# Attention softmax: four heads of sixteen with direct exponentials and accumulated sums

### What does this kernel compute?

```python
def _L0_xattn_ref(queries, keys, values, Wq, bq, Wk, bk, Wv, bv, Wo, bo):
    # queries (16, 64, 256), keys = values = context (16, 1601, 256); H, D = 16, 16
    q = (queries @ Wq + bq).reshape(N, L, H, D)
    k = (keys @ Wk + bk).reshape(N, S, H, D)
    v = (values @ Wv + bv).reshape(N, S, H, D)
    sm = jnp.einsum('nlhd,nshd->nlhs', q, k) / math.sqrt(D)
    sm = jax.nn.softmax(sm, axis=1)
    attn = jnp.einsum('nlhs,nshd->nlhd', sm, v).reshape(N, L, H * D)
    return attn @ Wo + bo
```

### What does the change do?

The number of direct heads goes from 3 to 4, and each direct head's exponential also gives its sum over the 64 queries as an accumulator output, written straight into `z`. GpSimd's two additions and VectorE's reduction then cover the other 12 heads. `z` is kept twice, one for each parity of the pair, and ScalarE waits for the reciprocals of two pairs before it writes there.

```diff
--- before.py
+++ after.py
@@ -41,7 +41,7 @@
 NK = KD * NCH
 RAW = 3
 SLOTS = 8
-DIRECT = 3
+DIRECT = 4
 
 
 DI, NS, NH, HD = 512, 64, 8, 64
@@ -434,9 +434,9 @@
         qbd = [sbuf(f"qbd{b}", [P, KD, HG, L]) for b in range(2)]
         prob = sbuf("prob", [P, SLOTS, H, L])
         mx = sbuf("mx", [P, 2, H])
-        half = sbuf("half", [P, H, L // 2])
-        quarter = sbuf("quarter", [P, 2, 2, H, L // 4])
-        z = sbuf("z", [P, 2, H])
+        half = sbuf("half", [P, H - DIRECT, L // 2])
+        quarter = sbuf("quarter", [P, 2, 2, H - DIRECT, L // 4])
+        z = sbuf("z", [P, 2, 2, H])
         rz = sbuf("rz", [P, 2, H])
         vn = sbuf("vn", [P, SLOTS // 2, 2, D])
         otmp = sbuf("otmp", [P, KD, HQ, L])
@@ -567,8 +567,8 @@
                 pool.wait_ge(exp_ready, g + 1)
                 if g:
                     pool.wait_ge(quarter_ready, g)
-                pool.tensor_tensor(half[0:rows, :, :], prob[0:rows, g % SLOTS, :, 0:L // 2],
-                                   prob[0:rows, g % SLOTS, :, L // 2:L], ALU.add).then_inc(half_ready, 1)
+                pool.tensor_tensor(half[0:rows, :, :], prob[0:rows, g % SLOTS, 0:H - DIRECT, 0:L // 2],
+                                   prob[0:rows, g % SLOTS, 0:H - DIRECT, L // 2:L], ALU.add).then_inc(half_ready, 1)
                 pool.wait_ge(half_ready, g + 1)
                 if g // 2 >= 2:
                     pool.wait_ge(z_ready, g // 2 - 1)
@@ -598,9 +598,12 @@
                 n, t, rows = tile(g)
                 act.wait_ge(sub_ready, g + 1)
                 part = ps_s[g % 2][0:rows, :, :].rearrange("p c (h l) -> p (c h) l", h=HC)
+                if g // 2 >= 2:
+                    act.wait_ge(rz_ready, 2 * (g // 2) - 2)
                 for h in range(H - DIRECT, H):
                     ins = nc.scalar.activation(prob[0:rows, g % SLOTS, h, :], part[:, h, :], ACT.Exp,
-                                               bias=mx[0:rows, g % 2, h:h + 1])
+                                               bias=mx[0:rows, g % 2, h:h + 1],
+                                               accum_out=z[0:rows, g // 2 % 2, g % 2, h:h + 1])
                 ins.then_inc(direct_done, 1)
                 rest = prob[0:rows, g % SLOTS, 0:H - DIRECT, :]
                 nc.scalar.activation(rest, rest, ACT.Exp).then_inc(exp_ready, 1)
@@ -719,11 +722,11 @@
             def scale_values(p):
 
                 dve.wait_ge(quarter_ready, 2 * p + 2)
-                nc.vector.tensor_reduce(z[:, :, :], quarter[:, p % 2, :, :, :], AX_X, ALU.add).then_inc(z_ready, 1)
+                nc.vector.tensor_reduce(z[:, p % 2, :, 0:H - DIRECT], quarter[:, p % 2, :, :, :], AX_X, ALU.add).then_inc(z_ready, 1)
                 dve.wait_ge(z_ready, p + 1)
                 for e in range(2):
                     nc.vector.reciprocal(rz[:, e, :].rearrange("p (c j h) -> p j c h", c=KD, h=HG),
-                                         z[:, e, :].rearrange("p (j c h) -> p j c h", c=KD, h=HG)).then_inc(rz_ready, 1)
+                                         z[:, p % 2, e, :].rearrange("p (j c h) -> p j c h", c=KD, h=HG)).then_inc(rz_ready, 1)
                 dve.wait_ge(rz_ready, 2 * p + 2)
                 dve.wait_ge(v_product, p + 1)
                 if p >= SLOTS // 2:
```

### What did one profiled run look like?

How to read it: one execution, slowest core, us unless ns; L and a number is a source line. 1 busy time by engine, 2 the same in 40 slices (tenths; PEclk the granted TensorE clock), 3 DMA queues, 4 the chain that set the end, 5 groups by cost and what they waited for, 6 DMA issues and landing times. The chain is left out here.

```text
span 1589.9 us, 33589 instructions
## 1 busy us (share of the span) xinstructions
PE 1357.1 (85%) x12662; PEld 1019.1 (64%) x12662; DVE 1343.8 (85%) x1703; ACT 1054.0 (66%) x2455; POOL 1004.6 (63%) x844
## 2 busy tenths in 40 slices
PE   5999999999999999977666766766766879999995
PEld 4788888888888888764333333333333657888884
DVE  4899999999999999986699999999999533666664
ACT  3666666666666666526699899899899223655652
POOL 1888888888888888646266667667666260344441
PEclk9999999999999999999799999999999989999998
DMA  4214121111111110006562200200000024788984
GB/s 122 58 51 123 43 81 48 36 44 41 45 36 43 43 43 23 1 13 161 126 103 41 38 9 1 46 1 1 1 1 1 1 106 164 273 300 310 311 303 148
DMA packets 106859, 132.90 MB, mean 84 GB/s; under 512 B 43274, under 2 KB 97617, under 8 KB 103256
## 3 DMA queue, kind: packets, MB, share of 16 engines
q1 hardware_dynamic: 96872, 61.58, 16.2%
q0 software_dynamic: 9840, 69.35, 12.1%
HBM read 110.45 MB, written 14.47 MB: 79 GB/s over the span
## 5 line engine op out<-in xcount | busy, mean ns | idle before, releaser
L570 POOL TENSOR_TENSOR half<-prob 128x512 f32<-128x512 f32 (+1 forms) x208 | 267.0, 1283 | 104.8 <-ACT prob L606 103.2
L602 ACT ACTIVATE prob<-ps_s,mx 128x64 f32<-128x64 f32 (+1 forms) x624 | 152.1, 323 | 235.6 <-DVE prob L715 235.6
L1365 DVE TENSOR_TENSOR state<-ps_u,state 128x1024 f32<-128x1024 f32 x252 | 296.7, 1219 | 4.3
L710 DVE TENSOR_REDUCE mx<-ps_s 128x16 f32<-128x1024 f32 (+1 forms) x208 | 253.0, 1216 | 10.5 <-PE ps_s L643 6.6
L1324 PE MATMUL ps_y<-state,cz 128*32 128x256 f32 x2048 | 247.6, 384 | 2.1 <-DVE state L1365 1.1
L1251 ACT ACTIVATE ps_a<-A,dt 128x256 f32<-128x256 f32 x504 | 210.4, 463 | 37.5 <-DVE state L1360 37.4
L643 PE MATMUL ps_s<-qbd,kT 64*128 64x256 f32 (+1 forms) x1664 | 215.9, 394 | 19.1 <-ACT prob L602 13.4
L715 DVE TENSOR_TENSOR prob<-ps_s,mx 128x832 f32<-128x832 f32 (+1 forms) x208 | 213.0, 1024 | 7.1
L1235 POOL TENSOR_TENSOR state<-direct,state 128x1024 f32<-128x1024 f32 x64 | 151.7, 2370 | 86.6 <-PE ps_y L1324 86.6
L1306 PE MATMUL ps_u<-x_rows,b_diag 48*128 48x256 bf16 x1024 | 78.7, 273 | 140.0 <-DVE state L1365 134.7
L606 ACT ACTIVATE prob<-prob 128x832 f32<-128x832 f32 (+1 forms) x208 | 190.8, 917 | 0.0
(11 more groups left out here) (263 smaller groups left out, 3148.9 us busy)
## 6 DMA issues: line engine op xcount, KB each, us to landing
raw<-in_ctxT_dram SPq DMA_DIRECT2D x80, 268.0 KB, 2.8
x_rows<-ssm_x SPq DMA_DIRECT2D x96, 64.0 KB
raw<-in_ctxT_dram SPq DMA_DIRECT2D x16, 261.0 KB, 2.8
b_diag<-blank SPq DMA_DIRECT2D x2, 2048.0 KB, 9.0
slot_rows<-blank SPq DMA_DIRECT2D x1, 3469.5 KB, 17.4
xg<-slot_rows SPq DMA_DIRECT2D x27, 128.0 KB
ssm_x<-xp SPq DMA_DIRECT2D x6, 384.0 KB, 3.9
back<-y_slots SPq DMA_DIRECT2D x8, 256.0 KB, 4.5
```

What stands on the lines that cost most here:

```text
L570: pool.tensor_tensor(half[0:rows, :, :], prob[0:rows, g % SLOTS, :, 0:L // 2], prob[0:rows, g % SLOTS, :, L // 2:L], ALU.add).then_inc(hal ...
L710: nc.vector.tensor_reduce(mx[0:rows, g % 2, :], part, AX_X, ALU.max, negate=True)\
L1365: nc.vector.tensor_tensor(h, flat(ps_u[k % 2][:, :, :]), h, ALU.add).then_inc(state_ready, 1)
```

### How fast was the old version?

| | |
|---|---|
| time, median of 3 | 1594.45 us (1591.89 to 1596.05) |
| the profiled execution | 1591.66 us, span 1589.9 us |
| busy share of the span | PE 85%, DVE 85%, ACT 66%, POOL 63% |
| mean granted TensorE clock | 0.982 |

### What was expected?

VectorE and TensorE together were taken to bound the attention. ScalarE's additions of 0.6 us a pair, against 0.15 slack shrunk by 0.05, left 0.4 us x 104 = 42 us lost: 1635 us, range 1580 to 1685.

### What happened to the run time?

The kernel now needs 2.2% more time.

The changed kernel takes 1629.55 us (median, 1624.51 to 1631.26) against 1592.36 us measured beside it: ratio 1.0225, 95% interval 1.021 to 1.0239. It is slower by 37.2 us.

A forecast was written before the change was run, and what follows sets the result against it.

The forecast's parts named there:

- a loss of about 0.4 us for each of the 104 pairs: Attention: ScalarE's additions beyond the slack cost 0.4 us a pair, 42 us in all; slower had chance 0.66.
- a chain that spans two pairs: Attention, direct heads releasing the score buffer to TensorE: both tiles' additions fall on it, 1.2 us per two pairs.
- the fourth head: ScalarE's direct heads: three take 0.73 to 0.75 us, so a fourth adds 0.245 us a tile.
- reading each accumulator: ScalarE's direct heads: four read-outs a tile, estimated at 0.1 us each, between nothing and 0.245 us.
- The shorter other exponential: ScalarE, each tile: the exponential of the remaining heads shortens by some 0.06 us.
- a fixed slack of 0.15 us a pair: Chain from direct heads to TensorE's later scores: estimated to absorb 0.15 us a pair, VectorE's part shrinking by 0.05.
- VectorE's gain: Attention: shorter subtractions and sum reduction save about 0.26 us a pair, 27 us in all, which turns into waiting.
- VectorE and TensorE set the pace together: Attention: TensorE busy 198.28 and VectorE 193.75 of 200 us, so both bound it with little room.
- its other outcome: Attention: accumulator output nearly free, TensorE's waits absorbed by score buffers, VectorE's 27 us come through, about 1568 us; faster 0.24.

### Why the prediction of a slower kernel was right, and which of its terms were off

**The main cause, shown.** The direct heads, which ScalarE exponentiates straight out of the score buffer, release that buffer to TensorE. Their time per tile grew from 0.73 to 1.29 us, and the odd tile's heads stand behind the context split and two key copies in ScalarE's program order. TensorE's weight loads for the scores waited 78.4 us instead of 25.4, and VectorE waited 69.0 us for scores instead of 4.3 (40 to 680 us). With the same work reordered, so that the odd tile's heads come ahead of split and copies, the changed kernel took 1603.91 instead of 1629.55 us: 25.6 of the 37.2 us came back. Against an unchanged kernel in that order, which took 1597.98 us, the change cost 5.9 us. In the profiled executions, from the ninth of the 208 tiles on, it cost 33.6 us in the old order and 2.8 in the new one. So most of the loss is the place of the longer heads in ScalarE's order, not the amount of ScalarE's work.

**Direction and size.** The forecast was 1635 us and a loss of about 0.4 us for each of the 104 pairs of context tiles; measured, 1629.55 us and 37.2 / 104 = 0.36 us a pair.

**The path.** The forecast had TensorE wait for the odd tile's heads, on a chain that spans two pairs, so that both tiles' additions fall on it once in two pairs. Over long stretches of the changed kernel's trace this is what stands there: the loads of the odd tile's scores are held up at 243.60 and 257.07 us, 0.11 us behind the last accumulator read, and go through undelayed in the pair between. In other stretches, as from 405 to 452 us, every pair is held up, by turns longer and shorter.

**What a head costs.** The forecast took 0.245 us for the fourth head and, as an estimate, 0.1 us for reading each accumulator. With four heads and no accumulator outputs the heads took 0.93 us, so the fourth costs 0.20; with them 1.29 us, so each read-out costs 0.36 / 4 = 0.09. Together 0.56 us against 0.645 forecast. The shorter other exponential gives back 0.05, but on the even tile alone: the odd tile's heads release the buffer ahead of it. The forecast took it, at 0.06, off both. So the two tiles add 2 x 0.56 - 0.05 = 1.07 us, against 1.2 forecast.

**The slack: a term of the wrong form, right in size by luck.** The forecast gave the chain a fixed slack of 0.15 us a pair, an estimate for which it named no row. The additions to the chain, worked out in the forecast's way, are half of what the two tiles of a pair add, less half of the 0.07 us by which the subtraction is shorter. A fourth head without read-outs added 0.14 us a pair, which a slack of 0.15 would have swallowed, and cost 10.4 us, 0.10 a pair. Three heads with read-outs added 0.26 and cost 16.5 us, 0.16 a pair. The change added 0.50 and cost 0.36. So what did not reach the time was 0.04, 0.10 and 0.14 us: no fixed slack, but about a third of each addition, as far as three points tell. At the size of this change that comes to nearly the 0.15 us assumed. The forecast's miss of 0.04 us a pair is mainly the heads, 0.6 us a pair against 1.07 / 2 = 0.535. That additions cost from the first on fits the kernel before, where the chain already ended last at times: TensorE waited 11 times, 11.3 us, for these heads.

**VectorE's gain.** The forecast had 27 us of saved work turn into waiting. Subtraction and reduction fell by 0.067 us a tile and 0.13 us a pair, 28 us in all, and none of it showed: the stretch from the first to the last maximum grew by 36.5 us, while VectorE's wait for scores rose by 64.7 us (40 to 680 us), about the sum of the two. This held.

**What the forecast saw only in part.** It said that VectorE and TensorE set the pace together. But in its other outcome, about 1568 us, where ScalarE's additions would cost nothing, VectorE's 27 us came through in full. With ScalarE's work reordered, TensorE waited no longer for the heads than in the kernel before (10.6 us against 11.3), and the changed kernel was still 11.5 us slower. Its TensorE then ran pairs of 6.26 us without a wait, the distance that it also keeps in undisturbed pairs of the kernel before. With four of TensorE's twelve value matmuls a pair left out as well, the changed kernel in the new order gained 10.5 us and the unchanged one nothing. So TensorE's own work stands in the way before VectorE's saving can show; with it lightened, the change gained 7.2 us of the 28.

**Open.** The new order costs the unchanged kernel 5.6 us. In its trace 4.3 us of this fall on the first eight tiles, where TensorE waits 3.9 us for low parts of the context, made later in that order; no run isolates these waits. Nor was the 5.9 us that the change still costs in the new order split further: VectorE's added waits for scores, 23.0 us against 3.6, and for GpSimd's sums, 5.6 against 3.9, stand in its trace.

### What carries over to other kernels?

Before work moves to an engine with idle time, look for what that engine releases. ScalarE was busy only 131 of 200 us, yet its direct heads free the buffer of TensorE, which was busy 198 of them, and behind other work in program order each 0.1 us more per tile cost 0.05 to 0.06 us a pair. When an addition to such a chain can't be avoided, put the release ahead of work that is needed later; that alone gave back 25.6 us here. And if two engines are both near the pace, shortening one shows at most up to the other: VectorE's 28 us showed nothing until TensorE had less to do, and 7.2 us then.

### What did the runs show of the hardware?

An accumulator output on ScalarE is a second instruction: each of the 832 ACTIVATEs of direct heads is followed by an ACTIVATION_READ_ACCUMULATOR. The ACTIVATE is about as long as one without (median 318 ns against 315), but the read, with a median of 212 ns in the record, pushes the next one back by 0.09 us: heads of 64 columns start 0.29 us apart instead of about 0.20. For 64 columns that is nearly half of a head again. The Trainium skill, page "ScalarE activation tables: per-element evaluation and per-set limits", section "What a function is on this engine", says that the accumulator output adds the fp32 results along the free dim into the engine's accumulator. This trace fits that, with an ACTIVATE that is hardly longer and a read of the accumulator behind each.
